# Row counts grouped in layer 0's outputs and the key transposes, and one pair of warming products left out, in a four-layer cross-attention model

**Profiler page.** The page is one execution under the profiler, slowest core; times in us unless marked ns, Lnnn a source line. Parts: engine busy times, 40 slices in busy tenths (PEclk is TensorE's granted clock), DMA queues, the critical chain, the costliest instruction groups (busy, mean ns, idle before and its releaser), DMA issues.

```text
span 169.0 us, 3793 instructions; the slowest of 8 cores (168.5 to 169.0 us)
## 1 busy us (share of the span) xinstructions
PE 160.8 (95%) x1334; PEld 130.5 (77%) x1334; DVE 124.0 (73%) x465; ACT 91.4 (54%) x244; POOL 58.1 (34%) x103
## 2 busy tenths in 40 slices
PE   6989999999899999999999999999999898999994
PEld 6757978688677865475578899978988786776993
DVE  5886674677967978974757996779568799835881
ACT  4545642355247641076556758459056764877581
POOL 7301696069901895012001000311316715301340
PEclk9999999999999999999999999999999999999999
DMA  4999994000000000000000000000000000000001
GB/s 80 226 300 276 254 340 173 4 2 0 0 0 6 0 4 0 0 0 4 0 0 0 6 0 0 19 0 17 0 0 4 0 2 0 4 0 4 0 4 31
DMA packets 3394, 7.43 MB, mean 44 GB/s; under 512 B 416, under 2 KB 2224, under 8 KB 3248
## 3 DMA queue, kind: packets, MB, share of 16 engines
q1 hardware_dynamic: 3056, 7.06, 14.4%
q10 hardware_dynamic: 320, 0.14, 0.3%
HBM read 6.93 MB, written 0.13 MB: 42 GB/s over the span
## 4 chain that ended last, share of the span: by engine, by line
PE 74%; DVE 12%; ACT 5%; POOL 4%; issue 3%; POOLq 1%; DVEq 0%; ACTq 0%
PE act_bank L409 39%; PE dve_bank L409 24%; PE act_bank L413 7%; PE dve_bank L413 3%; DVE CV L1889 2%; POOL lg L1446 2%; POOL rstd L1372 1%; DVE stats L1564 1%; DVE X L1659 1%; ACT QS L1044 1%; DVE mv L1569 1%; DVE XN L1585 1%; POOL pack_l L1425 1%; POOLq L132 1%; DVE QHX L1799 0%
## 5 line engine op out<-in xcount | busy, mean ns | idle before, releaser
L409 PE MATMUL act_bank<-ones_row 128*128 128x128 f32 x306 | 42.5, 288 | 1.4 <-POOL mv L1461 1.4
L1372 POOL TENSOR_TENSOR rstd<-mv,mhalf 128x1 f32<-128x1 f32 (+2 forms) x21 | 13.2, 630 | 80.0 <-DVE mv L1569 80.0
L409 PEld LDWEIGHTS act_bank<-ones_row 128*128 128x128 f32 x306 | 39.1, 201 | 1.8 <-POOL mv L1461 1.4
L409 PE MATMUL act_bank<-XT,pack_l 128*128 128x144 f32 (+4 forms) x92 | 19.1, 330 | 0.4 <-ACT XT L1044 0.4
L1129 ACT ACTIVATE probs_or_hidden<-act_bank 128x512 f32<-128x512 f32 (+4 forms) x36 | 15.0, 473 | 5.8 <-PE act_bank L409 5.7
L1068 ACT ACTIVATE probs_or_hidden<-act_bank 128x144 f32<-128x144 f32 (+1 forms) x32 | 10.4, 337 | 13.5 <-PE act_bank L409 13.1
L1793 DVE TENSOR_REDUCE QN<-dve_bank 128x3 f32<-128x462 f32 (+1 forms) x30 | 15.6, 573 | 1.3 <-PE dve_bank L409 1.1
L1659 DVE SCALAR_TENSOR_TENSOR X<-dve_bank,GATE,X 128x128 f32<-128x128 f32 x40 | 13.2, 346 | 3.5 <-PE dve_bank L409 2.6
L409 PEld LDWEIGHTS act_bank<-XT,pack_l 128*128 128x128 f32 (+1 forms) x92 | 13.2, 187 | 2.6 <-issue 0.8
L409 PE MATMUL dve_bank<-pack_l,probs_or_hidden 128*128 128x128 f32 (+1 forms) x128 | 14.6, 278 | 0.0
L409 PE MATMUL act_bank<-QS,KBM 128*128 128x128 f32 (+2 forms) x64 | 13.2, 313 | 0.4 <-ACT QS L1044 0.2
(11 more groups left out here) (306 smaller groups left out, 346.1 us busy)
## 6 DMA issues: line engine op xcount, KB each, us to landing
pack_l<-in_l SPq DMA_DIRECT2D x2, 768.0 KB, 10.3
pack_l2f<-in_l2f SPq DMA_DIRECT2D x1, 1024.0 KB, 17.8
pack_l<-in_l SPq DMA_DIRECT2D x1, 648.0 KB, 15.9
pack_l<-in_l SPq DMA_DIRECT2D x1, 640.0 KB, 18.8
pack_l<-in_l SPq DMA_DIRECT2D x1, 532.5 KB, 6.6
pack_l1f<-in_l1f SPq DMA_DIRECT2D x1, 512.0 KB, 12.7
rows<-in_rows SPq DMA_DIRECT2D x1, 460.0 KB, 13.6
pack_l<-in_l SPq DMA_DIRECT2D x1, 264.0 KB, 14.2
```

Source lines behind the costliest of these rows:

```text
L409: return pe.matmul(o, lhs, rhs, start=start, stop=stop, **k)
L1372: pool.tensor_tensor(rstd[:, n, 0:k], mv[:, n, 0:k, 1], mhalf[:, 0:k], ALU.pow).then_inc(norm_rstd, 1)
```

**Old kernel.**

| | before |
|---|---|
| median of 3 runs | 170.95 us (170.65 to 172.37) |
| the profiled execution's own time | 170.78 us |
| its span (slowest of 8 cores) | 169.0 us (168.5 to 169.0) |
| granted TensorE clock, all cores | 1.0 |
| TensorE busy | 160.8 us, 95% |
| VectorE, ScalarE, GpSimd busy | 73%, 54%, 34% |
| chain that ended last, by engine | PE 74%, DVE 12%, ACT 5%, POOL 4%, issue 3% |
| one warming instruction, mean | 288 ns (x306, 42.5 us) |

**Task.**

```python
def _L0_xattn_ref(hidden_states, visual_hidden_state):
    fusion_scores = jnp.einsum('bsd,bvd->bsv', hidden_states, visual_hidden_state)
    fusion_probs = jax.nn.softmax(fusion_scores, axis=-1)
    return jnp.einsum('bsv,bvd->bsd', fusion_probs, visual_hidden_state)
...
x = x + _L0_xattn_ref(_layernorm(x, axis=-1), ctx_1024)
x = x + _L0_ffn_ref(_layernorm(x, axis=-1), ...)      # 8 experts, the best 2 per token
x = x + _L1_xattn_ref(_layernorm(x, axis=-1), ctx_1024, ctx_1024, mask_Bx1xSxS2_bk0, ...)
x = x + _L1_ffn_ref(_layernorm(x, axis=-1), ...)      # quantised, with a convolution over 3 tokens
x = x + _L2_xattn_ref(...); x = x + _L2_ffn_ref(...)  # linear attention; 8 experts, the best one
x = x + _L3_xattn_ref(...); x = x + _L3_ffn_ref(...)
```

**Modification.** In `l0_out` the second tile takes its two products in the other order (128, 26, 26, 128 rows and no longer 128, 26, 128, 26). In `k_transposes` the transposes of one bank with 128 rows all come ahead of those with 26. In `l0_ffn` the two warming products are issued for FAR only. What is computed stays the same; a sum of two products is formed in the other order.

```diff
                 for i, k in enumerate(rows(s)):
                     o = b[0:k, i * D:(i + 1) * D]
-                    mm(o, tile(PNT[s], i, k), CN, stop=False)
-                    last = mm(o, tile(PNL[s], i, k), CL, start=False)
+                    sides = ((PNT, CN), (PNL, CL))
+                    for x, (p, v) in enumerate(sides[::-1] if i else sides):
+                        last = mm(o, tile(p[s], i, k), v, start=x == 0, stop=x == 1)
                 last.then_inc(dve_filled, 1)
...
             def l0_ffn(s, beside):
                 norm_t(1, s)
-                keep_warm(2)
+                if s == FAR:
+                    keep_warm(2)
                 wait_a("XT", 1, s)
...
                     b = open_a("KS", a, g0)
-                    for g in range(g0, g1):
-                        o = (g - g0) * C
-                        tr(b[:, o:o + P], KN[:, J * g:J * g + J, :].rearrange("p j w -> p (j w)"))
-                        last = tr(b[:, o + P:o + C], KNL[:, J * g:J * g + J, :].rearrange("p j w -> p (j w)"))
+                    for v, c0, c1 in ((KN, 0, P), (KNL, P, C)):
+                        for g in range(g0, g1):
+                            o = (g - g0) * C
+                            last = tr(b[:, o + c0:o + c1], v[:, J * g:J * g + J, :].rearrange("p j w -> p (j w)"))
                     last.then_inc(act_filled, 1)
```

**Forecast.** The prediction took TensorE to bound the kernel where the change acts, from 13 to 33 us. Outputs and key transposes, 0.4 us less each, gave 170.1 us (170.95 less 0.8), with a range of 169.3 to 170.9.

**Effect.** New time over old: 0.9950, so faster.

| | before | after |
|---|---|---|
| median of 22 runs each | 170.95 us | 170.18 us |
| ratio, 95% interval | | 0.9950 (0.9927 to 0.9973) |
| the profiled execution's own time | 170.78 us | 169.97 us |
| its span, slowest core (all cores) | 169.0 us (168.5 to 169.0) | 168.2 us (167.3 to 168.2) |
| granted TensorE clock | 1.0 | 1.0 (one core 0.999) |

A forecast was written before the change was run, and what follows sets the result against it.

The forecast's parts named there:

- The outputs' term: NEAR's outputs in layer 0: a row switch costs 0.19 us; of four switches two stay, 0.4 us less.
- The keys' term: Key transposes on the path: a pair has 0.21 us of switching; of four pairs' worth two stay, 0.4 us less.
- The parts put at nothing: FAR's outputs, NEAR's warming products (at most 0.05 us) and second key transposes (0.4 us turning idle): no gain.
- The ways to the other side: Gaps lower TensorE's clock, 4 us at half clock giving 172.2 us; or a just-in-time expert weight load cancels the gain.
- what follows hangs on TensorE: Behind the outputs and key transposes on the path: about 0.8 us of savings reach the end.

**Why the prediction was right in its time, and where two of its terms were off.**

**The main cause.** TensorE no longer switches as often between products with 128 rows and with 26, in two stages in which it sets the pace of all that follows. In layer 0's outputs for the second token set this saves 0.33 us (2.72 to 2.39 us to the first product of the experts, medians of 8 cores), and in the key transposes among the first set's experts 0.51 us (1.71 to 1.20 us). From the first of these products to the end the cores take 154.39 us in place of 155.18: 0.79 us, although three cores gain 0.13 to 0.18 us less in the first stage. The device time fell from 170.95 to 170.18 us (ratio 0.9950, 0.9927 to 0.9973). The forecast was 170.1 us.

**That the row count is the cause** is shown, not only argued. With the product's 26 rows padded to 128 with zeros, in the old alternating order, the products stood 0.22 us apart in place of 0.41, and the stage took 2.20 us. With 100 rows they stood 0.22 to 0.23 us apart too: not every change of the number costs, that between 128 and 26 does. And with the changed kernel's key transposes ordered so that the four with 26 rows stand together, two switches fewer, the time to the product behind fell from 1.20 to 1.00 us, and that of the stretch behind it by another 0.10. The weight loads show where the time goes. Between equal row counts the next load starts 0.11 us ahead of its product, across a switch it starts together with it. A product of 128 rows whose load was uncovered, but with equal rows behind it, took 0.32 us to the next start (15.68 to 16.00), so of a switch's 0.19 us some 0.10 go to the uncovered load and 0.09 pass before the load begins. The Trainium skill, in "TensorEngine Tiling (Array Packing)", section "Key Properties", says that changing the tiling mode drains TensorE. If a product over 26 rows is in another mode than one over 100 or 128, which no run shows by itself, 0.41 us in place of 0.22 agrees with that.

**The outputs' term, put at 0.4 us, was too large.** It counted two switches less at 0.19 us each. The one between the two products with 26 rows was worth that: they took 0.64 us together in place of twice 0.41, which is 0.18 us. The other, from a 26-row product into the transposes behind, was worth 0.14: 0.09 at the product, 0.05 at the transposes. A transpose is one instruction and loses less by an uncovered load than a product does: in another run one transpose behind a switch and ahead of equal rows took 0.16 us to the next start (22.68 to 22.84), where 0.11 is usual, and for a product it is 0.32 in place of 0.22. With this order alone put in, the sum to the end fell by 0.30 us.

**The keys' term, put at 0.4 us, was too small.** It took 0.11 us for an unswitched transpose of either kind. That holds with 128 rows, but those with 26 rows stream only 26 columns and follow each other faster: three of them and the switch back took 0.30 us (22.11 to 22.41), where one and the switch back had taken 0.17, so one more costs 0.065 us. A pair, which took 0.43 us, would take 0.11 and 0.065 without switches; it has 0.26 us of switching and not 0.21, and two pairs' worth is 0.51. With this grouping alone the stage fell from 1.71 to 1.20 us and the sum to the end by 0.51. The two errors, 0.07 us too much and 0.1 too little, nearly cancel, and that the sum came out so near is in part luck.

**The parts put at nothing gave nothing.** Leaving out the warming products of the second set and grouping the second key transposes, without the rest, left the sum at 155.19 us against 155.18 (ratio 0.9995, 0.9949 to 1.0040). The first product of that set's experts starts when ScalarE's copy ends, with or without the warming products; behind the second key transposes TensorE idles for 0.39 us until VectorE's quantised x is there. The first token set's outputs, which were reordered too, were held for worthless, as TensorE waits for ScalarE's probabilities behind them. After the change its first weight load there still waits for them on all 8 cores, 0.39 to 0.81 us. No run takes this part by itself, and the 0.79 us are counted from behind it.

**The ways to the other side didn't happen.** The granted clock stayed at 1.0, its 2.4 GHz level, with an idle gap of 0.47 us at 30 us and one of 0.40 at 92. No weight load landed too late: the stretches between the changed stages took 5.44 and 7.35 us as before, within 0.01.

**What the prediction missed** is how near the next wait is. It held that what follows hangs on TensorE, and said nothing of VectorE's normalised x, which the transposes behind the outputs read. On three of 8 cores the stage now takes 0.13 to 0.18 us more than on the other five; on each of the three the transposes start 0.10 us after VectorE has written that x. With the rows padded, TensorE got to these transposes earlier still, and x was done just 0.10 us before they started (16.75 and 16.85 us), so faster products alone would bring no more there.

**What to carry to other kernels.**

Where a contraction falls into a full tile and a small rest on the path, order the products so that those with the rest's rows stand together, across outputs and across PSUM banks; or pad the rest with zeros where the moving columns stay as many, which here gave 0.52 us in a stage where reordering gave 0.33 and cost 0.01 to 0.02 us ahead of it. Price a switch by the starts in the timeline, a switched against an unswitched neighbour of the same shape, and not with the pace of another shape. Off the path the same grouping is worth nothing: look for the wait behind it first.

**What the runs showed of the hardware.**

- A change from 128 rows to 26 or back costs TensorE 0.19 us between float32 products (0.41 us from start to start in place of 0.22) and 0.13 us between float32 transposes (0.26 us a pair). A pair of which the second leads from a transpose into a product cost 0.30 us. Going from 128 to 100 rows costs none (0.22 us apart, the same as with 128). Where between 26 and 100 rows the border lies was not tried.
- With 128 rows on both sides the weight load for a transpose of the normalised x started at 15.07 us, 0.11 us ahead of that transpose at 15.18 and within the running product. The Trainium skill, in "TensorE: Matmul & The Clock Gate", section "The mechanism", says that weight loads overlap with running products only when the row groups differ; a few lines ahead it also lets a load that targets the background weight buffer be pulled ahead. Here the loads between equal row counts of 128 overlap, which goes against the first of the two sentences and agrees with the second, and those across 128 and 26 rows don't. The measurement decides.
- A product's row count has no price of its own: a float32 product of 128 columns took 0.22 to 0.23 us with 100 and with 128 rows in the padded kernels, and the four instructions of two products with 26 rows in a row started 0.11 us apart.
